# A two-layer banded transformer, an exponential-decay block and a mixture of experts: counting semaphores in place of meetings of all engines

## What was changed

Semaphores are no longer cleared: `START` holds, for each of them, the count at which a layer begins, and every wait adds it through `at(...)`. All meetings (`end_round`, `Stages`, the meeting of the set-up) are gone. The transfers that the first embedding and projection need are issued first and most constants later. The blocks of the output projection are taken in the order 1, 2, 3, 0, 4 to 7, the first two inside the attention stage's last steps. At the end of a layer the first block of the next layer is projected; at the end of a batch the next batch is embedded. The last layer's second norm no longer writes transposed output. The key rows of the padding bias are written once for each batch instead of once for each layer. ScalarE issues the zeroing of the expert buffers after the third hidden tile instead of at the head of `SEQ_C`. The stage after the layers waits for each block's residual.

```diff
+ORDER = (1, 2, 3, 0, 4, 5, 6, 7)
...
+def block_of(i):
+    return ORDER[i] if i < NB else i - NB
...
-        def end_round(eng, r, clears=False):
-            eng.drain().then_inc(arrive, 1)
-            eng.wait_ge(arrive, 5 * r + 5)
-            eng.sem_inc(spare, 1)
-            if clears:
-                eng.sem_clear(range(first, last + 1))
-            eng.drain().then_inc(go, 1)
-            eng.wait_ge(go, 5 * r + 5)
-            eng.sem_inc(spare, 1)
...
+            def at(s, k, q=None):
+                return START[s.num][rnd if q is None else q] + k
...
         def _(sp):
-            for dst, src in consts[:early]:
-                sp.dma_start(dst, src).then_inc(const_in, 16)
-            sp.wait_ge(const_in, 16 * len(consts))
-            sp.sem_inc(setup, 1)
-            sp.wait_ge(setup, 5)
+            load_ids(0)
+            sp.dma_start(colc[:, :], cols).then_inc(first_in, 16)
+            sp.dma_start(embs[:, :], emb).then_inc(first_in, 16)
+            load_qkv(0)
+            load_rows(0)
+            sp.dma_start(stack[R_BIAS:R_MAX, 0:H, :].rearrange("p h t -> p (h t)"), qrows).then_inc(rows_in, 16)
+            sp.dma_start(stack[R_MAX:K_ALL, H:2 * H, :].rearrange("p h t -> p (h t)"), krows).then_inc(rows_in, 16)
             for b in range(B):
                 for l in range(L):
+                    if l == 0:
+                        sp.wait_ge(kb_ready, b + 1)
+                        for h in range(H):
+                            sp.dma_start(stack[R_BIAS:R_MAX, H + h, :], kbrow[0:1, :, :]).then_inc(kb_out, 16)
+                    if rnd:
+                        sp.wait_ge(y_mm, at(y_mm, 0))
+                        sp.wait_ge(ln_out, at(ln_out, 0))
+                        sp.wait_ge(resid_ready, at(resid_ready, 0))
                     load_rest(l)
+                    if rnd == 0:
+                        for dst, src in consts:
+                            sp.dma_start(dst, src).then_inc(const_in, 16)
...
-                    load_qkv(1 - l)
-                    sp.wait_ge(wqkv_in, 32)
-                    sp.wait_ge(wrest_in, 128)
-                    end_round(sp, b * ROUNDS + 1 + l)
+                    if rnd + 1 < B * L:
+                        sp.wait_ge(v_mm, at(v_mm, NB))
+                        load_qkv(1 - l)
+                    if l == L - 1 and b + 1 < B:
+                        sp.wait_ge(p2_pool, at(p2_pool, U - U // SHARE))
+                        sp.wait_ge(p2_dve, at(p2_dve, U // SHARE))
+                        load_ids(b + 1)
...
         def _(act):
-                    sg.meet()
-                    act.wait_ge(wrest_in, 128)
-                    per = E // (B * L)
-                    for e in range((b * L + l) * per, (b * L + l + 1) * per):
-                        act.dma_start(xs[e * REGION:(e + 1) * REGION, :].rearrange("(r p) w -> p r w", p=P),
-                                      zrow[:, :].unsqueeze(1).to_broadcast([P, REGION // P, RW])).then_inc(zeroed, 16)
-                    for kind, i in SEQ_C:
+                    act.wait_ge(wrest_in, 128 * (rnd + 1))
+                    for kind, i in seq_c(rnd):
+                        if kind == "emb":
+                            emb_out(b + 1, i)
+                        if kind == "next":
+                            first_pieces(0, rnd + 1)
...
                             nc.scalar.activation(hid[:, m, :], ps[6 + i % 2][:, :], ACT.Relu).then_inc(h_relu, 1)
-                    sg.meet()
-                    end_round(act, b * ROUNDS + 1 + l)
+                            if i == 2:
+                                per = E // (B * L)
+                                act.wait_ge(late_ready, 1)
+                                for e in range(rnd * per, (rnd + 1) * per):
+                                    act.dma_start(xs[e * REGION:(e + 1) * REGION, :].rearrange("(r p) w -> p r w", p=P),
+                                                  zrow[:, :].unsqueeze(1).to_broadcast([P, REGION // P, RW])).then_inc(zeroed, 16)
...
         def _(dve):
+            dve.wait_ge(first_in, 32)
+            one_hot(0)
+            scale_queries(0)
+            pad_rows(0)
...
+                        if kind == "hid" and i == 0 and rnd + 1 < B * L:
+                            scale_queries(rnd + 1)
+                            if l == L - 1:
+                                one_hot(b + 1)
...
         def _(pe):
+                        if s == U + 2:
+                            pe.wait_ge(wrest_in, 128 * (rnd + 1))
+                            pe.wait_ge(og_ready, at(og_ready, 1))
+                            y_block(0)
+                            y_block(1)
...
-                    sg.meet()
-                    pe.wait_ge(wrest_in, 128)
-                    for kind, i in SEQ_C:
+                    for kind, i in seq_c(rnd):
+                        if kind == "emb":
+                            embed(b + 1, i)
+                        if kind == "next":
+                            project(0, rnd + 1)
+                        if kind == "next_v":
+                            project_v(0, rnd + 1)
...
+def seq_c(rnd):
+    last = rnd % L == L - 1
+    seq = []
+    for kind, i in _seq_c():
+        if kind == "tr" and i >= NB and last:
+            continue
+        if rnd + 1 < B * L:
+            if (kind, i) == ("tr", 14) and not last:
+                seq.append(("next", 0))
+            if (kind, i) == ("tr", 15) and not last:
+                seq.append(("next_v", 0))
+            if last and kind == "y" and i >= NB + BPC:
+                seq.append(("emb", i - NB - BPC))
+        seq.append((kind, i))
+    if rnd + 1 < B * L and last:
+        seq += [("next", 0), ("next_v", 0)]
+    return seq
```

More of the change, by code:

```diff
@@ L88, in sb, with sem @@
             return ctx.enter_context(nc.sbuf_tensor(name, shape, dt))
[L90 to L96, removed]
+        def sem(name):
+            return ctx.enter_context(nc.semaphore(name))
         ps = [ctx.enter_context(nc.psum_tensor(f"bank{i}", [P, CH], F32)) for i in range(8)]
@@ L233, in program @@
         pfull = hid[0:H, 0:4, :].rearrange("p (i a) b -> p i (a b)", i=2)
[L234 to L257, removed]
+        padw = tuple(t[0:1, :, :].rearrange("p a b -> p (a b)").bitcast(F32)[:, 0:T] for t in (p1, p2))
+        const_in = sem("const_in")
+        gathered = sem("gathered")
+        setup = sem("setup")
+        zeroed = sem("zeroed")
+        tables = sem("tables")
+        scattered = sem("scattered")
+        moe_own = sem("moe_own")
+        xt_in = [sem(f"xt_in{i}") for i in range(XBUF)]
+        w_copied = sem("w_copied")
+        xt_mm = sem("xt_mm")
+        xt_copied = sem("xt_copied")
+        e_mm = sem("e_mm")
+        e_relu = sem("e_relu")
+        ey_mm = sem("ey_mm")
+        o_ready = sem("o_ready")
+        dest_ready = sem("dest_ready")
+        o_out = [sem(f"o_out{i}") for i in range(OBUF)]
         ids_in = sem("ids_in")
@@ L285, in program @@
         glob_ready = sem("glob_ready")
+        wq_ready = sem("wq_ready")
+        kb_ready = sem("kb_ready")
+        first_in = sem("first_in")
+        ident_in = sem("ident_in")
+        ones_ready = sem("ones_ready")
+        late_ready = sem("late_ready")
         v0_mm = sem("v0_mm")
@@ L363, in program @@
         mw_in = sem("mw_in")
-        first, last = min(s.num for s in work_sems), max(s.num for s in work_sems)
-        assert last - first + 1 == len(work_sems)
-        ROUNDS = 1 + L
+        bo2_ready = sem("bo2_ready")
+        decay_ready = sem("decay_ready")
+        per_layer = [
+            (1, (f_mm, f_max, f_norm, ft_mm, f1_ready, f2_ready, og_mm, og_ready, oc_mm, oc_copied, v0_mm, v0_ready, glob_ready,
+                 wq_ready)),
+            (2, (f_exp,)),
+            (NB, (qk_mm, v_mm, qk_hi, qk_rest, qk_mid, qk_lo, qk_again, v_hi, v_rest, v_mid, v_lo, sg_mm, mt_mm, m_hi, m_rest,
+                  m_mid, m_lo, eg_rest, et_mm, et_copied, dg_ready, eg_ready, at_mm, at_copied, ev_dve)),
+            (2 * NB, (ev_act, comb, y_mm, y_stats, y_rstd, resid_ready, z_ready)),
+            (3 * NB, (tr_mm,)),
+            (U, (nat_mm, max_done, t_mm, p32_ready, p1_ready, pv_mm)),
+            (U - U // SHARE, (p2_pool,)),
+            (U // SHARE, (p2_dve,)),
+            (2 * (FF // P), (h_mm, h_relu)),
+            (48 * NB // 2, m_in),
+        ]
+        START = {s.num: [n * q for q in range(B * L + 1)] for n, group in per_layer for s in group}
+        for s in (z_mm, ln_out):
+            START[s.num] = [NB * (q // L) * (2 * L - 1) + 2 * NB * (q % L) for q in range(B * L + 1)]
         class Link:
@@ L522, in _, with at @@
         def _(pool):
+            rnd = 0
+            def at(s, k, q=None):
+                return START[s.num][rnd if q is None else q] + k
             ch = Link(pool, pool_own)
[L524 to L528, removed]
-                ch.link(nc.gpsimd.memset(t, value))
[L531 to L537, removed]
```

(146 more changed lines are left out.)

371 lines of the change are left out of this document (157 added, 214 removed).

## The computation

```python
def _L0_tok_ref(call, pad_mask, ...):        # B, T = 2, 1024; D, H, W, L, FF = 192, 12, 128, 2, 768
    x = emb[call]
    for l in range(L):
        a = _longformer_attn(x, att_mask, Wq[l], bq[l], Wk[l], bk[l], Wv[l], bv[l], Wo[l], bo[l], W, gidx)
        x = _ln(x + a, g1[l], beta1[l])
        h = jax.nn.relu(x @ W1[l].T + b1[l]) @ W2[l].T + b2[l]
        x = _ln(x + h, g2[l], beta2[l])
    x = _ln(x, gf, betaf)
    return x @ Wc.T + bc

h = _L0_tok_ref(...)
h = h + _L0_attn_ref(_layernorm(h), ...)     # decay scan, 5-tap convolution, gelu feed-forward
h = h + _L0_ffn_ref(_layernorm(h), ...)      # gate, top 1 of 8 experts of 128 x 512 x 128
```

## Baseline

| What | Before |
|---|---|
| median of 3 runs | 993.16 us (992.84 to 994.09) |
| profiled execution: time, span | 995.26 us, 993.5 us |
| mean granted TensorE clock | 0.93 |
| PE busy | 833.4 us (84%) |
| DVE, ACT, POOL busy | 592.4, 597.0, 550.0 us |
| chain that ended last | PE 61%, DVE 14%, ACT 7%, issue 6%, DMA 6%, POOL 4% |

### One profiled run, no edit

How to read it: one execution, slowest core, us unless ns; L and a number is a source line. 1 busy time by engine, 2 the same in 40 slices (tenths; PEclk the granted TensorE clock), 3 DMA queues, 4 the chain that set the end, 5 groups by cost and what they waited for, 6 DMA issues and landing times.

```text
span 993.5 us, 23915 instructions
## 1 busy us (share of the span) xinstructions
PE 833.4 (84%) x8499; PEld 634.8 (64%) x8499; DVE 592.4 (60%) x1891; ACT 597.0 (60%) x1654; POOL 550.0 (55%) x823
## 2 busy tenths in 40 slices
PE   2899988979899889499998897989989958873775
PEld 0677756657777557277775666777756737762775
DVE  2588845338987352369873523888634357976342
ACT  1579984338899733277998333889963235642443
POOL 2458875533588652255886533358855355576242
PEclk9899997989999999799999798999988969995898
DMA  2210004102000060131000500200006050001220
GB/s 80 76 45 3 4 16 136 52 8 79 3 4 3 20 182 1 40 91 29 4 3 20 172 10 12 76 3 4 4 20 181 1 192 1 1 34 54 70 77 22
DMA packets 39251, 45.46 MB, mean 46 GB/s; under 512 B 7313, under 2 KB 34032, under 8 KB 38978
## 3 DMA queue, kind: packets, MB, share of 16 engines
q1 hardware_dynamic: 17706, 20.59, 7.1%
q10 hardware_dynamic: 19156, 18.60, 6.5%
q0 software_dynamic: 2272, 4.74, 1.5%
HBM read 22.10 MB, written 21.59 MB: 44 GB/s over the span
## 4 chain that ended last, share of the span: by engine, by line
PE 61%; DVE 14%; ACT 7%; issue 6%; DMA 6%; POOL 4%; POOLq 1%; ACTq 1%; SPq 1%; DVEq 0%
PE bank L1448 6%; PE bank L1385 5%; PE bank L1458 4%; PE bank L1459 4%; PE bank L1409 4%; PE bank L1336 4%; PE bank L1278 4%; PE bank L1388 3%; ACT p L720 3%; PE bank L1339 3%; PE bank L1289 3%; DMA xt<-xs 3%; DMA wqb<-in_wqkv 2%; PE bank L1257 2%; PE bank L1258 2%
## 5 line engine op out<-in xcount | busy, mean ns | idle before, releaser
L575 POOL TENSOR_TENSOR p<-p 128x384 f16<-128x384 f32 (+1 forms) x320 | 270.3, 857 | 107.3 <-ACT p L720 98.6
L958 DVE TENSOR_REDUCE nmx<-bank 128x1 f32<-128x384 f32 (+1 forms) x384 | 190.8, 512 | 32.6 <-PE bank L1339 28.2
L719 ACT ACTIVATE p<-bank 128x384 f32<-128x384 f32 (+1 forms) x384 | 174.0, 453 | 40.4 <-PE bank L1388 26.1
L720 ACT ACTIVATE p<-bank 128x384 f16<-128x384 f32 (+1 forms) x384 | 174.5, 455 | 0.0
L1385 PE MATMUL bank<-stack 103*128 103x128 bf16 x1056 | 144.6, 221 | 1.8 <-ACT stack L731 0.7
L1388 PE MATMUL bank<-bandb,idb 128*128 128x128 bf16 x672 | 135.0, 221 | 0.0
L1336 PE MATMUL bank<-stack 100*128 100x384 bf16 (+1 forms) x384 | 119.8, 312 | 1.6 <-DVE nmx L958 1.3
L1409 PE MATMUL bank<-vst,p 128*128 128x49 bf16 x2112 | 114.7, 185 | 0.0
L1385 PEld LDWEIGHTS bank<-stack 103*128 103x128 bf16 x1056 | 88.0, 98 | 26.2 <-issue 16.3
L1339 PE MATMUL bank<-bandb,idb 128*128 128x128 bf16 x672 | 100.5, 218 | 0.0
L1409 PEld LDWEIGHTS bank<-vst,p 128*128 128x128 f16 x2112 | 90.9, 97 | 9.1 <-issue 0.8
(11 more groups left out here) (259 smaller groups left out, 1887.4 us busy)
## 6 DMA issues: line engine op xcount, KB each, us to landing
xs<-zrow ACTq DMA_DIRECT2D x8, 2193.0 KB, 14.3
xt<-xs SPq DMA_DIRECT2D x23, 129.0 KB, 2.1
w2s<-in_w SPq DMA_DIRECT2D x4, 576.0 KB
mwbs<-in_mwb SPq DMA_DIRECT2D x1, 2064.0 KB, 8.6
mw2s<-in_mw SPq DMA_DIRECT2D x1, 2048.0 KB, 12.9
lnrow<-in_lnr SPq DMA_DIRECT2D x4, 480.0 KB
stack<-mtr SPq DMA_DIRECT2D x96, 3.0 KB
wqb<-in_wqkv SPq DMA_DIRECT2D x6, 218.2 KB
```

The costliest lines, as they stand in the source:

```text
L575: nc.gpsimd.tensor_tensor(p2[:, u % RING, 0:w], p32[:, u % RING, 0:w], p1[:, u % RING, 0:w], ALU.subtract).then_inc(p2_pool, 1)
L719: nc.scalar.activation(p32[:, s % RING, 0:w], ps[2 + s % 3][:, 0:w], ACT.Exp).then_inc(p32_ready, 1)
L720: nc.scalar.activation(p1[:, s % RING, 0:w], ps[2 + s % 3][:, 0:w], ACT.Exp).then_inc(p1_ready, 1)
L958: nc.vector.tensor_reduce(nmx[:, vn % 3, h:h + 1], nat_bank(v)[:, 0:w], AX.X, ALU.max, negate=True).then_inc(max_done, 1)
```

## Expected

Where the change acts, dependence across meetings, not engine throughput, was taken as the bound. Gains of 55 us, less 6 us of zeroing stall and 2 us for padding rows, left 47 us: 946 us, range 931 to 960.

## On the chip

Change in run time: -4.5%.

The changed kernel takes 946.88 us (median of 4 runs, 946.39 to 950.78) against 993.0 us (median of 4, 991.26 to 994.09): a ratio of 0.9546, 95% interval 0.9517 to 0.9575. Its profiled execution took 950.78 us, with a span of 949.0 us.

The account below looks back on a forecast made before the run.

Parts of the forecast that it names:

- restart: Layer boundary: TensorE is spared it when the next projection fills the idle 4.9 us; both together 5.5 us, twice.
- The rival, that drains and hand-shakes alone held some 30 us: Forecast for putting the eight joint meetings back: about 30 of 46 us return, near 977 us; no chance given.
- Start: First weight load goes out at about 2.6 us, lands near 16, and projection starts there: 11 us gained.
- Batch joint: Between batches: embedding moves into the layer's end, costing about 3 us there; 20.70 becomes about 4: 17 us gained.
- Layer joints: Between layers of one batch: next projection fills idle 4.9 us and spares the restart: 5.5 us, twice, 11 us.
- Output projection: Behind attention: output statistics start near 161.2 instead of after 164 us: 3 us, four times, 12 us gained.
- Two blocks go ahead: Reason for the output projection's 3 us: two of its blocks run ahead of the last attention work.
- Zeroing: Hidden layer: ScalarE's 2.75 us issue of zeroing transfers moves there; 1.5 us of stall, four times, 6 us lost.
- Padding rows: Padding-bias rows, written after VectorE's query scaling, may hold the first scores: some 2 us lost.
- Unused transposes and the start of the last stage: Eight unused transposes per batch dropped and the last stage started block-wise: 4 us gained together.
- The way to the other side: Data chains set the gaps, the 55 us return as waits, 11 us of issue added: 1004 us; slower 0.02.

## Review

### Why the prediction was right in its total, and where its steps missed

The forecast was 946 us, and 946.88 was measured. The gains were forecast as 55 us and the stretches of the trace give 56.6; the losses were forecast as 8 us and came to 12.1. The total came out closer than its terms, and that is luck: a loss that the forecast did not have was made up by terms that it had too small.

**Main cause of the outcome.** Two things of like size, shown by leaving one out. First, the ids and the projection weights of each batch are loaded ahead of need instead of behind a meeting. The kernel before paid a load in full at its start and once more between the batches, as its chain of waits there shows:

```profile
408.34 12.25 DMA wqb<-in_wqkv
...
422.09 1.65 PE bank L1257 x2
```

With both loads issued again only behind the constants and behind the first batch's last product, and nothing taken ahead, the kernel took 973.88 us instead of the 950.53 with nothing taken ahead and early loads, 23 us more. By stretches the loads are 22.7 us of this: 9.45 at the start and 17.47 between the batches, less some 4.2 of other VectorE work that this variant put behind the second load. The constants, issued first in it, gave 5.4 us back, and lesser differences add the rest. The load itself did not become shorter (12.35 us from issue to landing before, 12.57 after); it was issued at 2.65 us instead of 14.47, and for the second batch during the layer before. The Trainium skill, page "DMA: Bandwidth & Descriptors", section "Rules for kernel authors", advises to issue a transfer early and wait on its semaphore late; this trace agrees, with the first projection at 15.71 instead of 28.34 us. Second, all the rest without meetings: that late-loading kernel, which has no meetings and takes nothing ahead, is still 0.9784 of the kernel before, 21.5 us less, though it keeps the zeroing's loss. Its trace is shorter than that of the kernel before by 3.1 us at the start, 10.8 at the three joints, 8.8 from the first scores to the first hidden tiles, 2.8 ahead of the closing stage and 2.9 in the last part, and longer by 5.4 in the hidden layer. How these 21.5 us divide between the meetings, the order of the blocks and the transposes left out was not tried.

**Meetings.** Put back into the changed kernel, the eight meetings at the joints cost 7 to 9 us by the times (960.33 us), and 16 us of the layers by the traces, either fewer than the 21.5 us of that second half. Where the next work is already done or loaded, a meeting costs the wait for the slowest engine, 1.11 us for VectorE at the first output projection and 1.39 us for TensorE at the first layer's end, and then the clock: over the layers the same matmuls were busy for 692.0 us instead of 679.8, at a granted clock of 0.95 instead of 0.97. The forecast had of this only a "restart", some 0.6 us beside the 4.9 us of idle time at each layer joint. The rival, that drains and hand-shakes alone held some 30 us, fell with that.

**Start: 11 us forecast, 12.6 measured.** The mechanism was as put: the load at 2.65 us landed at 15.2 and projection followed at 15.71.

**Batch joint: 17 us forecast, 19.0 measured.** The step was right in size, but it gave the credit to the embedding's place at the layer's end. With the embedding, and all else that was taken ahead, behind the layer again and the loads early, the joint (here from the output product to the next attention's first product, of which the maxima are taken) is 43.00 us, against 44.06 in the changed kernel; with the load late as well it is 60.47, and 62.76 in the kernel before. What had filled the joint was mostly the load, not the embedding.

**Layer joints: 5.5 us each forecast, 5.9 measured.** The step that failed is the reason given: the next layer's projection filling idle time. Without it, and without meetings, a joint takes 43.04 us, with it 42.15, before 47.85. 0.9 of 5.7 us came from taking the block ahead. Of the other 4.8 us, 1.7 to 2.0 go with the clock: from the first projection to the first product of the maxima the kernel before took 14.10 and 14.40 us at 0.86 and 0.81, the one with nothing ahead, with the same blocks to project, 12.44 us at 1.00. That the rest comes from engines going on as soon as their own input is there fits the traces and was not tried alone.

**Output projection: 3 us each forecast, 10.56 in four measured.** The size held at 2.6 us. "Two blocks go ahead" accounts for the smaller part: with nothing taken ahead the four stretches grow by 3 to 4 us.

**Zeroing: 1.5 us of stall each forecast, 1.36 measured.** The mechanism was as put; issued behind the sixth hidden tile it costs TensorE nothing in that stretch (11.80 us instead of 13.0 to 13.3).

**Padding rows: 2 us of loss forecast, not there.** The stretch in which they would stand grew by 0.33 us in one trace of the changed kernel, and was 0.5 us shorter than before in the other.

**Unused transposes and the start of the last stage: 4 us forecast, 2.8 measured.** That is what the stretch ahead of the closing stage lost (36.34 to 33.58 us, the same in both traces of the changed kernel); the first batch's share stands within the batch joint and was not separated. The last part behind it was 0.75 us longer in one trace and 1.1 us shorter in the other.

**The step left out: SyncE as one line of issues.** The forecast priced the constants' move as a gain at the start only. They now stand in SyncE's order ahead of the first rows of maxima, and TensorE waited 5.50 us for those. With the constants behind these rows the stretch from the first product of the maxima to the first score fell from 31.18 to 25.91 us. This loss of 5.3 us was balanced by terms taken too small, at the start (1.6 us) and at the batch joint (2.0 us), and by the padding rows' 2 us that did not come.

The way to the other side, all gaps being data chains and the full issue time on the path, did not come: the gaps closed.

### What to carry to other kernels

Before counting what a meeting costs, look at what is issued behind it: a load that takes 12 us from issue to landing and is first asked for behind a meeting was worth more here than the meeting, and can be moved early without touching the order of the compute work. Once no engine waited for the others' whole stage, taking blocks of the next stage ahead by hand was worth some 4 of 950 us in the traces, and nothing that the times could tell; try the plain version first. Price a pause of TensorE by more than its length: look at the granted clock of the matmuls behind it. A transfer that is moved off the start stands somewhere else in its issuing engine's order: follow that engine's issues up to the next small transfer that a busy engine waits for.

### What the runs showed of the hardware

An issue of a transfer can hold the issuing engine for far longer than its usual 0.43 us: SyncE spent 5.93 us on that of `w2s` (576 KB) and 6.96 us on the next (`lnrow`, 480 KB), both in the timeline of the changed kernel, and later 4.39 us on the decay column's 512 bytes, a third of the 14 us (44.43 to 58.41) that the 17 constants stood ahead of the rows of maxima. The Trainium skill, page "DMA: Bandwidth & Descriptors", section "Issuing engines are not separate DMA queues", calls the time to initiate a transfer usually small beside the transfer; for the decay column this trace differs. Where the constants were issued ahead of everything, its issue took 0.54 us, and behind the first rows of maxima 1.50 us; so it is not the column itself, and what was issued ahead of it is the likely reason, which was not tried alone.

TensorE's granted clock, of its levels 1.2 and 2.4 GHz, moves times by more than a us where the instructions are the same. From the first projection to the first product of the maxima of the first layer, ahead of anything that differs between them, the changed kernel's two traces took 15.05 us at 0.78 and 14.21 us at 0.88, the kernel with the zeroing moved 17.43 us at 0.71. Behind the batch joint the kernel with the zeroing moved ran 5 us of projections and transposes at 0.80, the changed kernel at 1.00, both after 5 us in which TensorE had been busy for 3.02, at 0.86 and at 1.00. The windows, first of the kernel with the zeroing moved:

```profile
390.00:395.00 5.00, 3.02 (x17) 2.16 (x16) 2.53 (x7) 1.83 (x5) 4.66 (x10) 0.86 0.23 57
395.00:400.00 5.00, 5.00 (x37) 3.83 (x36) 2.44 (x7) 3.54 (x7) 2.89 (x7) 0.80 0.25 78
```

then of the changed kernel, 2.5 us later in its span, with 51 matmuls instead of 37 in the second:

```profile
392.50:397.50 5.00, 3.02 (x22) 2.13 (x21) 2.52 (x7) 2.28 (x5) 4.66 (x10) 1.00 0.25 68
397.50:402.50 5.00, 5.00 (x51) 3.70 (x50) 3.50 (x9) 4.28 (x9) 3.27 (x7) 1.00 0.23 72
```

From the output product to the next first product of the maxima that joint took 45.51 us instead of 44.06.
